# Attention in a fused vision tower: TensorE's sum and denominator groups placed by a table of 15 bursts per half

### What does this kernel compute?

```python
qkv = (x @ qkv_w + qkv_b).reshape(Bw, Nw, 3, nh, dh)          # 4 images, 3136 tokens, 8 heads of 32
q, k, v = (qkv[:, :, 0], qkv[:, :, 1], qkv[:, :, 2])
attn = jnp.einsum('bnhd,bmhd->bhnm', q * scale, k)
...
attn = jax.nn.softmax(attn + bias[None], axis=-1)
out = jnp.einsum('bhnm,bmhd->bnhd', attn, v).reshape(Bw, Nw, Cd)
return out @ proj_w + proj_b
```

### What does the change do?

TensorE's 33 groups of a half are put in one list by the score at which they would come due, and issued in bursts by a table: each entry says how many scores, how many maxima and then how many groups. The last three groups of the list (`LAG`) are issued in the next half. Before, each `weigh` had a place of its own, four scores apart, and the totals were put with one of them. VectorE's places for `keep_out` and the reciprocals become counts of maxima in a table.

```diff
+BURSTS = [(0, 1, 1), (9, 9, 1), (17, 16, 5), (26, 24, 1), (35, 32, 1), (36, 35, 3), (37, 38, 2),
+          (42, 43, 2), (59, 58, 2), (60, 61, 1), (64, 66, 4), (78, 78, 2), (90, 89, 2), (99, 97, 4),
+          (100, 100, 2)]
+LAG = 3
+KEEP_OUT_AT = 14
+RECIPS_AT = (33, 36, 56, 56, 88, 88, 96, 97)
...
-            bursts = {i: [] for i in range(TILES)}
-            for t in range(KT):
-                i = HG * (t + 1) + 3
-                bursts[i % TILES].append((weigh, t, i >= TILES))
-            bursts[HG * 4 + 3].append((total, 0, False))
-            for k, tiles in enumerate(SUM_TILES):
-                i = HG * tiles[-1] + 15
-                while not bursts[i % TILES]:
-                    i += 1
-                bursts[i % TILES].append((total, k + 1, i >= TILES))
...
+            groups = [(HG * (t + 1) + 3, weigh, t) for t in range(KT)]
+            groups.append((HG * 4 + 1, total, 0))
+            groups += [(HG * tiles[-1] + 14, total, k + 1) for k, tiles in enumerate(SUM_TILES)]
+            groups.sort(key=lambda group: group[0])
+            lagging = len(groups) - LAG
+
+            def burst(x, first, n):
+                for g in range(first, first + n):
+                    _, what, k = groups[(g + lagging) % len(groups)]
+                    if g >= LAG:
+                        what(x, k)
+                    elif x.has_before:
+                        what(before(x), k)
...
-                done = 0
-                for i in range(TILES):
-                    score(x, i // HG, i % HG)
-                    while done < len(slot) and (done + 1) * TILES <= (i + 1) * len(slot):
-                        fill(y, *slot[done])
+                done, at, issued = 0, 0, 0
+                for until, maxes_by, n in BURSTS + [(TILES, MAXES_HALF, 0)]:
+                    left, behind = until - at, maxes_by - done
+                    for r in range(left):
+                        while done < maxes_by - behind + (2 * behind * (r + 1) + left) // (2 * left):
+                            if done < len(slot):
+                                fill(y, *slot[done])
+                            done += 1
+                        score(x, (at + r) // HG, (at + r) % HG)
+                    at = until
+                    while done < maxes_by:
+                        if done < len(slot):
+                            fill(y, *slot[done])
                         done += 1
...
+                    burst(x, issued, n)
+                    issued += n
...
-            KEEP_AT = 4
-            RECIP_SCORES = [2 * HG * (k + 3) + HG for k in range(RECIPS)]
-
...
-                pieces = [scores * len(slot) // TILES for scores in RECIP_SCORES]
+                pieces = [at * len(slot) // MAXES_HALF for at in RECIPS_AT]
                 for at in range(len(slot) + 1):
-                    if at == KEEP_AT * int(x.has_next) and x.has_before:
+                    if at == KEEP_OUT_AT * len(slot) // MAXES_HALF and x.has_before:
                         keep_out(x.h - 1, 1 - x.v)
```

More of the change, by code:

```diff
@@ L993, in full_attention @@
         ENTRIES = len(entries)
+        MAXES_HALF = len(slots[0])
         assert ENTRIES % MB == 0
@@ L1298, in fill @@
                 mm.then_inc(m_ready, 1)
-            bursts = {i: [] for i in range(TILES)}
-            for t in range(KT):
-                i = HG * (t + 1) + 3
-                bursts[i % TILES].append((weigh, t, i >= TILES))
-            bursts[HG * 4 + 3].append((total, 0, False))
-            for k, tiles in enumerate(SUM_TILES):
-                i = HG * tiles[-1] + 15
-                while not bursts[i % TILES]:
-                    i += 1
-                bursts[i % TILES].append((total, k + 1, i >= TILES))
-            for i in bursts:
-                bursts[i].sort(key=lambda item: not item[2])
+            groups = [(HG * (t + 1) + 3, weigh, t) for t in range(KT)]
[10 more added lines that the diff above has]
+                        what(before(x), k)
             def half(x):
@@ L1315, in half @@
                 slot = [(e, n) for e, n in slots[y.s] if not (n and last_phase(y))] if x.has_next else []
-                done = 0
-                for i in range(TILES):
-                    score(x, i // HG, i % HG)
-                    while done < len(slot) and (done + 1) * TILES <= (i + 1) * len(slot):
-                        fill(y, *slot[done])
-                        done += 1
[L1322 to L1326, removed]
+                done, at, issued = 0, 0, 0
[11 more added lines that the diff above has]
+                            fill(y, *slot[done])
+                        done += 1
+                    burst(x, issued, n)
+                    issued += n
+                assert issued == len(groups)
             def before(x):
@@ L1338, in _ @@
             end = Half(FIRST_ROUND, HALVES - 1)
[L1339 to L1343, removed]
+            for _, what, k in groups[lagging:]:
+                what(end, k)
         @block.scalar
```

### What did one profiled run look like?

How to read it: one execution, slowest core, us unless ns; L and a number is a source line. 1 busy time by engine, 2 the same in 40 slices (tenths; PEclk the granted TensorE clock), 3 DMA queues, 4 the chain that set the end, 5 groups by cost and what they waited for, 6 DMA issues and landing times. The chain is left out here.

```text
span 5963.6 us, 120463 instructions
## 1 busy us (share of the span) xinstructions
PE 5727.8 (96%) x37250; PEld 3420.2 (57%) x37250; DVE 4361.9 (73%) x8512; ACT 3325.2 (56%) x6852; POOL 4549.5 (76%) x1503
## 2 busy tenths in 40 slices
PE   5999999999999999999999999999999999985898
PEld 4777776555555555555555555555555555533566
DVE  4777777878787777777777777777787777736540
ACT  2545554266666666666666666666666666654332
POOL 2444444599999998999999899999999999982343
PEclk9999999799999999999999999999999999997999
DMA  2322334111011111101111110111111001006432
GB/s 68 104 96 95 105 98 143 44 39 39 20 40 37 31 28 41 39 20 40 37 31 28 41 39 20 40 37 31 28 40 39 19 20 29 17 10 182 127 84 47
DMA packets 197571, 308.56 MB, mean 52 GB/s; under 512 B 38038, under 2 KB 162334, under 8 KB 193998
## 3 DMA queue, kind: packets, MB, share of 16 engines
q1 hardware_dynamic: 181958, 280.23, 17.0%
q0 software_dynamic: 12432, 19.38, 1.7%
q10 hardware_dynamic: 2680, 2.63, 0.1%
HBM read 178.45 MB, written 124.50 MB: 51 GB/s over the span
## 5 line engine op out<-in xcount | busy, mean ns | idle before, releaser
L1390 DVE TENSOR_REDUCE tops<-ps_m 128x1 f32<-128x448 f32 x5600 | 3112.6, 617 | 841.3 <-PE ps_m L1293 807.9
L1366 ACT ACTIVATE prob<-ps_s 128x448 f32<-128x448 f32 (+1 forms) x5600 | 2608.0, 549 | 1665.7 <-PE ps_s L1229 1643.3
L1199 POOL TENSOR_TENSOR tile_sum<-tile_sum,prob 128x1792 f32<-128x1792 f32 x560 | 2258.8, 4034 | 45.2
L1229 PE MATMUL ps_s<-queries,keys 97*128 97x448 f32 (+1 forms) x5600 | 2202.5, 396 | 13.2 <-ACT prob L1366 7.6
L1293 PE MATMUL ps_m<-keys,queries 96*128 96x448 f32 x5600 | 2093.7, 380 | 11.8 <-POOL ident_r L1177 9.2
L1199 POOL TENSOR_TENSOR tile_sum<-prob 128x1792 f32<-128x1792 f32 x392 | 1577.5, 4024 | 336.5 <-ACT prob L1366 336.3
L1229 PEld LDWEIGHTS ps_s<-queries,keys 97*128 97x128 f32 (+1 forms) x5600 | 1045.8, 187 | 1143.6 <-ACT prob L1366 724.2
L1245 PE MATMUL ps_o<-prob,values 128*32 128x448 f32 x11200 | 1342.2, 551 | 0.2 <-ACT prob L1366 0.2
L1293 PEld LDWEIGHTS ps_m<-keys,queries 96*128 96x128 f32 x5600 | 1063.5, 190 | 206.1 <-DVE tops L1390 73.7
L1245 PEld LDWEIGHTS ps_o<-prob,values 128*32 128x32 f32 x11200 | 226.9, 108 | 375.0 <-issue 249.3
L1257 PE MATMUL ps_d<-tile_sum,ones 128*32 128x448 f32 x3136 | 368.6, 542 | 8.4 <-POOL tile_sum L1199 8.4
(11 more groups left out here) (185 smaller groups left out, 4093.9 us busy)
## 6 DMA issues: line engine op xcount, KB each, us to landing
queries<-q_parts SPq DMA_DIRECT2D x288, 192.0 KB, 4.0
keys<-k_parts SPq DMA_DIRECT2D x96, 392.0 KB, 7.4
xT<-in_x SPq DMA_DIRECT2D x56, 224.0 KB, 2.5
hidden_and_bias<-base SPq DMA_DIRECT2D x28, 448.0 KB, 3.1
q_parts<-hi SPq DMA_DIRECT2D x56, 224.0 KB, 1.9
q_parts<-lo SPq DMA_DIRECT2D x56, 224.0 KB, 1.9
k_parts<-hi SPq DMA_DIRECT2D x56, 224.0 KB, 1.9
k_parts<-lo SPq DMA_DIRECT2D x56, 224.0 KB, 1.9
```

Source lines behind the costliest of these rows:

```text
L1199: nc.gpsimd.tensor_tensor(tile_sum[sum_of(x, k)][:, :, :], left, prob[:, t % SLOTS, :, :], ALU.add).then_inc(summed, 1)
L1229: mm = nc.tensor.matmul(o[:, 0:CH], keys[x.u][:, j, at:at + k], queries[x.v][:, j, own:own + CH], start=True, stop=not last, skip_group_ch ...
L1366: nc.scalar.activation(prob[0:k, t % SLOTS, j, :], ps_s[0:k, score_bank(x.hm, i), 0:CH], ACT.Exp).then_inc(exp_done, 1)
L1390: nc.vector.tensor_reduce(tops[0:rows, j, r - blocks[0], c:c + 1], ps_m[0:rows, e % MB, 0:CH], AX.X, ALU.max).then_inc(m_used, 1)
```

### How fast was the old version?

| what | us | share of the span |
|---|---|---|
| median of 3 runs | 5970.44 | |
| span of the profiled execution | 5963.6 | |
| TensorE matmul busy | 5727.8 | 96% |
| GpSimd busy | 4549.5 | 76% |
| VectorE busy | 4361.9 | 73% |
| ScalarE busy | 3325.2 | 56% |
| additions of GpSimd, 952 of them (line 1199) | 2258.8 + 1577.5 | |
| score matmuls, 5600 (line 1229) | 2202.5 | |
| matmuls for the maxima, 5600 (line 1293) | 2093.7 | |
| `weigh` matmuls (line 1245) | 1342.2 | |
| `total` matmuls from the sums (line 1257) | 368.6 | |

### What was expected?

TensorE was taken to bound, GpSimd close behind. Openings saved 3.3 us a half, stalls added 2.0 us: net 1.3 us a half, 73 us in all, giving 5897 us, range 5835 to 5965.

### Did it help?

Run time stayed within half a per cent, down by 0.13%.

| | before | after |
|---|---|---|
| median of 20 runs each, us | 5967.83 | 5960.74 |
| ratio of after to before | | 0.9987, 95% interval [0.9981, 0.9993] |
| span of the profiled execution, us | 5963.6 | 5961.4 |

The change makes the kernel about 7 us faster, 0.13%, where 73 us (to 5897 us) were forecast.

A forecast was written before the change was run, and what follows sets the result against it.

The forecast's parts named there:

- What bounds the kernel: In ten halves before the change, TensorE is busy 99.6% and bounds; GpSimd, at 92%, is close behind.
- What an opening costs: TensorE's switch into a burst costs 0.23 plus 0.10 us; ten fewer openings save 3.3 us a half, 185 us in all.
- That long stretches cost stalls: In stretches of 17, 14 and 12 scores, VectorE's 0.56 us per maximum lags TensorE's 0.41 us a pair.
- The size of the stalls: Longest stretch 0.9 us, next two about 0.4 us each, nine at the start 0.3 us: 2.0 us a half.
- The sum: Per half, 3.3 us saved on openings against 2.0 us of stalls: net 1.3 us, 73 us in all.
- The way to slower: GpSimd's sums come late for totals in long bursts; 4 us of stalls a half, 6010 us; slower given 0.12.

### Why the prediction failed in size and was right in kind

Main cause of the outcome: the kernel saved ten openings of bursts, 3.3 us a half, and lost 3.0 us a half to new stalls of TensorE in the stretches between the bursts, because ScalarE and VectorE empty three PSUM banks each more slowly than TensorE fills them (a half is the handling of 448 queries, an opening the switch from the large score and maximum matmuls to a burst of small groups and back). With both engines' work on the banks halved, the changed kernel took 5817.0 us and not 5960.7 us, and the stalls between matmuls fell from 3.3 to 0.2 us a half; the kernel before gained only 37 us from the same edit.

- What bounds the kernel (TensorE, GpSimd close behind): right. TensorE was busy 754 of 757 us in a stretch of ten halves before, and 753 of 757 us after. GpSimd, 92% busy, became a limit only when ScalarE and VectorE were relieved; then it was 95% busy and TensorE's bursts grew by 0.8 us a half waiting for its sums.
- What an opening costs (0.33 us, so 185 us in all for ten a half): right. The starts of the matmuls give 0.337 us before and 0.340 us after, and with eight openings more the kernel before took 6112.1 us, 0.33 us for each. The small matmuls use 32 columns of the array each, the scores 128. By the Trainium skill, "TensorEngine Tiling (Array Packing)", Key Properties, a change of the tiling mode, not merely of the tile, drains TensorE. The trace agrees: the price appears at each border between the two kinds and not between sum and denominator groups, which have one shape (a burst of two groups lasts 1.64 us and one of a single group 0.89 us, 0.75 us for the further group).
- That long stretches cost stalls, as one engine's bank is not free in time: right in kind, and in size for the longest (0.9 us said, 0.90 us measured for 17 scores with 15 maxima). Some of that agreement was luck. The forecast put it all on VectorE, at 2.22 / 4 = 0.56 us a maximum, a quotient that counts the last operation in full; the starts are 0.53 us apart, and by them VectorE alone makes the last maximum of the stretch 0.64 us late. The rest came from ScalarE on top: with VectorE's work halved 0.6 us stayed, so both hold this stretch, and their holds overlap.
- The size of the stalls, 2.0 us a half: this is the step that failed. They were 3.3 us (0.25 us of such loss had been there before). 14 and 12 scores cost 0.59 and 0.69 us where 0.4 us each was said. One stretch of 8 and three of 9 scores, put at nothing, cost 0.75 us together, and a stretch of 4 scores with 5 maxima, put at nothing too, 0.25 us; the nine at the start of the half cost 0.20 us and not 0.3 us. Stretches of 4 scores with 5 maxima had lost 0.28 us each in the kernel before as well, two in most halves.
- Why it was too small: the forecast checked the last maximum of each long stretch against VectorE's spacing, and ScalarE not at all. A bank is free at the end of the operation that reads it, and an exponential lasts 0.55 us though the exponentials start 0.44 us apart (7.63 us for 17 of them, one length taken off). With 17 scores to 15 maxima TensorE can deliver a score every 0.40 us, two in a row at times. ScalarE's three banks are full from the fifth score of a stretch on: with VectorE relieved, the fourth and fifth score of the longest stretch took 0.67 us together, and 0.57 us with ScalarE relieved too. With VectorE's maximum over half of its columns (5889.2 us) three of the stretches of 8 and 9 scores still lost 0.17 to 0.21 us each.
- The sum: 3.3 - 2.0 = 1.3 us a half was said, and 75.33 - 75.05 = 0.28 us was measured, 16 us for 56 halves if all were alike; the whole kernel gained 7 us. The last two halves, which the forecast took to be like the others, became 11 us longer (140.0 to 150.8 us). In the very last one TensorE's granted clock was 0.84, where it had been 1.00; why it fell stays open.
- The way to slower (GpSimd's sums late for the long bursts): did not come about. In the changed kernel the bursts took 26.87 us a half, which is what 33 groups take without a wait. It was the right place to look next, as the relieved kernel showed.

Not tried alone: VectorE's new order, and ScalarE relieved without VectorE.

### What carries over to other kernels?

Grouping work to save switches on the bounding engine also makes its other work denser between the groups. Compare its delivery rate there with the drain rate of every consumer, counting from the end of each consumer's operation and with the number of buffers, for each stretch, the middling ones too. Take the drain rate from the starts of back-to-back operations: busy time divided by their count is a little high. A share of busy time (ScalarE 61%, VectorE 78% here) doesn't show this limit; when it is lifted, look for the next engine in line.

### What did the runs show of the hardware?

- Going from 128-column to 32-column matmuls and back cost TensorE 0.33 to 0.36 us in bursts of one to four groups and 0.38 us in bursts of five (a group counted as 0.7475 us), in the five kernels whose bursts don't wait for a sum.
- ScalarE's exponential from PSUM of 448 columns lasts 0.55 us, but starts 0.44 us after the one before; VectorE's maximum lasts 0.61 us and starts 0.53 us after the one before. For throughput the spacing counts, for the release of a bank the duration.
- GpSimd's additions took 4.03 us in the kernels before and after the change, whatever the order on the others.
